# Three whole-group additions of a language-model tower computed on VectorE in place of GpSimd

## The chip, the cores and the metric

The kernel runs on one core of one Trainium2 chip. The metric is the device time of one execution in microseconds (us), the median of several runs. A profiled execution stands beside it, whose trace gives the start and the duration of every instruction.

## What is computed

4096 tokens (4 sequences of 1024), model width D = 256. Cut to what matters:

```python
h = emb_table[x] + positional_encoding
x1 = layernorm(h)                                   # enters the attention layer
xn = layernorm(x1) * n1w + n1b
q, k, v = xn @ wq + bq, xn @ wk + bk, xn @ wv + bv  # 16 heads of 16
ret = (q k^T * 0.25 * decay) v                      # causal retention, normalized per head
a = x1 + (silu(xn @ wg + bg) * gn(ret)) @ wo + bo
a = a + (silu(u) * g) @ w_out + b_out               # u, g from layernorm(a) @ w_in + b_in
hf = h + a
z = layernorm(hf)                                   # 32 experts, top 2, capacity 308
out = hf + sum over 2 experts of weight * (gelu(z @ w1 + b1) @ w2 + b2)
```

Everything is float32. Matrix products are made of three products of a high and a low part (`h` and `l` at the end of a tile's name).

## The kernel before

The 4096 tokens are 8 groups (G = 8) of 512 (J = 4 tiles of 128). After a prologue come nine steps, s = 0 to 8, and then 32 experts. Step s works on two groups at once: it does the attention of group s (`first`, steps 0 to 7) interleaved by hand with the feed-forward layer and the routing of group s - 1 (`second`, steps 1 to 8), and it prepares group s + 1 (`ahead`, steps 0 to 6). Each engine has its own program with one `step` function; the order of its lines is the order of that engine's queue, and engines meet only at semaphores. An engine that waits holds up everything behind the wait on its queue.

The tiles that the change touches are all 128 partitions of 4 x 256 float32 values, that is, one whole group:

- `hres[0..1]`: the gathered embedding rows of a group, to which the positions (`pe_tab`) are added. GpSimd gathers them with four indirect transfers (line 421, semaphore `emb_landed`); SP loads `pe_tab` (line 380, `pe_in`).
- `a[0..1]`: the normalized group (line 863), to which the output bias `row[:, 1, :]` is added and then, half by half, the attention's output (`residual`, line 1196).
- `hf`: the sum of `hres` and `a` of the group before; the feed-forward output is then added to it (`ffn_sum`, line 1177), and it goes to `out` (line 377).

In the kernel before, GpSimd does the three additions over a whole group, each in one instruction: the positions in `head` (line 436, signals `h_set`; group 0 alone is added by VectorE in line 870), the bias in `a_plus_bo` (line 456, `abo_set`), and `hres` + `a` at the head of its step (line 494, `hx_set`). Its queue in a step is: wait for the group before (`wo_taken`, `out_done`, `xt_set`, `wt_set`), add into `hf`, gather group s + 1 (it overwrites the `hres` that the addition has just read), scatter the rows of group s - 2 to the experts' slots (eight indirect transfers, line 482), `head` (wait for the gather, load the next indices in line 432, add the positions), `head_roots` (six small operations for the norm), four roots for the per-head norm (line 505), two for the routing norm (line 512), `a_plus_bo` for group s + 1, one root (line 522) and one power (line 526).

VectorE's queue in a step, as far as the change and the prediction's steps touch it: keys and routing counts, the low parts of x2 (line 1111), v with its bias (line 1117), then interleaved the gated products of the feed-forward layer (`glu`, line 1033, and `split`, line 1042), four causal masks (`mask`, line 1050, four instructions for each of the chunks c = 0 to 3), the states (lines 1061 to 1066), after the second mask and `glu(2)` the statistics of group s + 1 (`head_stats`, lines 841 and 845), later its norm (`head_norm`, line 863), the per-head norm (lines 1075 to 1083), `ffn_sum`, the low parts of xn, `gated`, `next_rows` (line 1167, it overwrites the rows that the scatters read), two evacuations of the queries of group s + 1 (line 894), the two halves of `residual` with their statistics (lines 1196 and 1200), and the choice of experts with `second_shift` (line 1215) and the counts (line 933).

TensorE makes for each chunk c the scores of the next chunk only after the mask of the present one, in `chunk`: the product of the masked scores with v waits for `sc_masked`. All matmuls are recorded under line 1339. At the end of a step it waits for both halves of `residual` (`wo_taken`) before it goes on with the keys of the next step.

The waits of the first addition of a step:

```python
wait_apart(pool, wo_taken, 2 * s)
wait_apart(pool, out_done, 16 * p)
wait_apart(pool, xt_set, 2 * p)
wait_apart(pool, wt_set, p)
pool.tensor_tensor(hf[:, :, :], hres[1 - par][:, :, :], a[1 - par][:, :, :], ALU.add).then_inc(hx_set, 1)
if ahead:
    wait_apart(pool, hx_set, s)
    gather(s + 1, 1 - par)
```

Of the kernel before, what the change touches and what calls it, by code (L numbers as in the profile page):

```python
# [10 lines left out]
ALU = mybir.AluOpType  # L11
# [3 lines left out]
P = 128  # L15
B, S, D = 4, 1024, 256
T = B * S
KD = D // P
H, HD = 16, 16
J = 4  # L20
# [63 lines left out]
def build(nc, idx, emb, consts, positions, empty, vecs, rows, wq, wk, wv, wg, wo, w_in, w_out, gate_w, gate_b, w1, b1, w2, b2,  # L84
          out, xe):
    ctx = ExitStack()
    with ctx:
# [12 lines left out]
        row = sb("row", [P, 2, D])  # L100
# [33 lines left out]
        hres = [sb(f"hres{n}", [P, J, D]) for n in range(2)]  # L134
        a = [sb(f"a{n}", [P, J, D]) for n in range(2)]
        an = sb("an", [P, J, D])
        pe_tab = sb("pe_tab", [P, J, D])
# [30 lines left out]
        hf = sb("hf", [P, J, D])  # L168
# [67 lines left out]
        qk_full, qk_taken = sem("qk_full"), sem("qk_taken")  # L236
# [54 lines left out]
        def wait(eng, s, n):  # L291

            if isinstance(n, int) and n <= 0:
                return
            eng.wait_ge(s, n)

        def wait_apart(eng, s, n):

            wait(eng, s, n)
            if not isinstance(n, int):  # L300
                eng.sem_inc(passed, 1)
# [111 lines left out]
        def _(pool):  # L413
# [11 lines left out]
            def head(g, par):  # L425
                if g == 0:
                    for j in range(J):
                        pool.wait_ge(emb_first[j], 16)
                else:
                    wait_apart(pool, emb_landed, 16 * J * g)  # L430
                if not isinstance(g, int) or g < G - 1:
                    pool.dma_start(idxg[:, :], idx[g + 1]).then_inc(idx_in, 16)
                if g == 0:
                    return
                wait_apart(pool, pe_in, 16 * (g + 1))
                pool.tensor_tensor(hres[par][:, :, :], hres[par][:, :, :], pe_tab[:, :, :],  # L436
                                   ALU.add).then_inc(h_set, 1)

            def head_roots(g, par):

# [10 lines left out]
                wait_apart(pool, va_h_set, 3 * g + 3)  # L451
                pool.tensor_tensor(r2, va_h, half[:, 0:J], ALU.pow).then_inc(r2_set, 1)

            def a_plus_bo(g, par):
                wait_apart(pool, an_set, g + 1)
                pool.tensor_tensor(a[par][:, :, :], a[par][:, :, :],
                                   row[:, 1, :].unsqueeze(1).to_broadcast([P, J, D]), ALU.add).then_inc(abo_set, 1)

            gather(0, 0)
            pool.memset(half[:, :], -0.5).then_inc(consts_set, 1)  # L460
            pool.memset(euler[:, :], float(np.e)).then_inc(consts_set, 1)
# [4 lines left out]
            head(0, 0)  # L466
            head_roots(0, 0)
            gather(1, 1)
            pool.wait_ge(xnl_set, KD)
            a_plus_bo(0, 0)  # L470

            def scatter(s):

# [12 lines left out]
            def step(s, par, first, second, ahead, seq):  # L486
                p = s - 1
                if second:

                    wait_apart(pool, wo_taken, 2 * s)  # L490
                    wait_apart(pool, out_done, 16 * p)
                    wait_apart(pool, xt_set, 2 * p)
                    wait_apart(pool, wt_set, p)
                    pool.tensor_tensor(hf[:, :, :], hres[1 - par][:, :, :], a[1 - par][:, :, :], ALU.add).then_inc(hx_set, 1)  # L494
                    if ahead:
                        wait_apart(pool, hx_set, s)
                        gather(s + 1, 1 - par)
                scatter(s)
                if ahead:
                    head(s + 1, 1 - par)  # L500
                    head_roots(s + 1, 1 - par)
                if first:
                    for c in range(J):
                        wait_apart(pool, gve_set, NN * s + c + 1)
                        pool.tensor_tensor(grst[:, H * c:H * (c + 1)], gvar[:, H * c:H * (c + 1)], half[:, 0:H],  # L505
                                           ALU.pow).then_inc(grst_set, 1)

                def root_3(i):
                    if not second:
                        return  # L510
                    wait_apart(pool, ve_3_set, 2 * p + i + 1)
                    pool.tensor_tensor(r_3[:, 2 * i:2 * i + 2], ve_3[:, 2 * i:2 * i + 2], half[:, 0:2],
                                       ALU.pow).then_inc(r_3_set, 1)

                root_3(0)
                root_3(1)
                if ahead:
                    wait_apart(pool, qk_taken, 4 * (s + 1) + 1)
                    a_plus_bo(s + 1, 1 - par)
                if first:  # L520
                    wait_apart(pool, ve_2_set, s + 1)
                    pool.tensor_tensor(r_2, ve_2, half[:, 0:J], ALU.pow).then_inc(r_2_set, 1)
                if second and s < G:
                    wait_apart(pool, dl_set, s)

                    pool.tensor_tensor(ed, euler[:, :], dl, ALU.pow).then_inc(ed_set, 1)
# [301 lines left out]
        def _(dve):  # L828
# [23 lines left out]
                return n + ahead + which  # L852

            def head_stats(g, par, n_bn):
                wait(dve, h_set, g)
                stats(hres[par], st_h, mv_h, stats_h, n_bn)

# [160 lines left out]
            def step(s, par, first, second, ahead, seq):  # L1018
# [93 lines left out]
                if first:  # L1112
                    dve.wait_ge(v_centred, 2)
                    for i in range(2):
                        wait(dve, v_full, 2 * s + i + 1)
                        for jj in range(2):
                            last = dve.tensor_tensor(own_columns(2 * i + jj, 0, 8),
                                                     bank[i][:, jj * D:(jj + 1) * D].rearrange("p (g r d) -> p g r d", g=8, r=2),
                                                     row[:, 0, :].rearrange("p (g r d) -> p g r d", g=8, r=2), ALU.add)
                        last.then_inc(v_taken, 1)  # L1120
                glu(0)
                mask(0)
                split(0)
# [66 lines left out]
                def residual(i):  # L1190
                    if not first:
                        return
                    if i == 0:
                        wait(dve, abo_set, s + 1)
                    wait(dve, wo_full, 2 * s + i + 1)
                    dve.tensor_tensor(a[par][:, 2 * i:2 * i + 2, :], bank[2 + i][:, :].rearrange("p (j d) -> p j d", j=2),
                                      a[par][:, 2 * i:2 * i + 2, :], ALU.add).then_inc(wo_taken, 1)
                    wait_apart(dve, wo_taken, 2 * s + i + 1)
                    for j in (2 * i, 2 * i + 1):
                        last = dve.bn_stats(st_2[:, j, :], a[par][:, j, :])  # L1200
                    if i == 1:
                        n_bn = bn_count(s, ahead, 1)
                        last.then_inc(bn, 1)
                        wait_apart(dve, bn, n_bn)
                        for j in range(J):
                            last = dve.bn_aggr(mv_2[:, j, :], st_2[:, j, :])
                        last.then_inc(stats_2, 1)
                        wait(dve, stats_2, s + 1)
                        dve.tensor_scalar(ve_2, mv_2[:, :, 1], EPS, None, ALU.add).then_inc(ve_2_set, 1)
# [609 lines left out]
```

## Time and profile before

| | |
|---|---|
| median of 3 runs | 1050.63 us (1050.45 to 1051.52) |
| profiled execution, its own time | 1052.91 us |
| its span, first to last instruction | 1051.1 us |
| mean granted TensorE clock | 0.986 of full speed |
| the nine steps with the prologue | about the first half of the span |
| the 32 experts | the second half |

An engine's busy time is the sum of its instructions' durations. Names in the rows: PE is TensorE, DVE is VectorE, ACT is ScalarE, POOL is GpSimd, SP is SyncE. L1050 is line 1050 of the kernel before. In a row of the timeline the first two numbers are start and duration in us; what stands in brackets at the end is how long the engine had been idle before the row, and what ended that.

### The profile page before, as it was taken

Reading aid. Unit: us, or ns where it says so; the run is one execution under the profiler, and the core shown is the slowest. Engines: PE = TensorE matmul, PEld = TensorE weight load, DVE = VectorE, ACT = ScalarE, POOL = GpSimd, SP = SyncE. Lnnn points to the kernel's source line nnn. Section 1 sums busy time; section 2 is a strip of 40 time slices with the busy share of each in tenths; the row PEclk is TensorE's granted clock in tenths of the full one; section 3 lists DMA queues with packets and bytes.
Section 4 is the critical chain, followed back from the end, with each engine's and each line's share of the span. In section 5 each row is a group of like instructions: output and inputs, shape, how many; then the busy total and the mean of one; then the engine's idle time right before and its main releaser. Section 6 shows DMA issues by size and latency. Waiting matters only on the chain.

```text
span 1051.1 us, 24238 instructions
## 1 busy us (share of the span) xinstructions
PE 983.0 (94%) x8847; PEld 878.2 (84%) x8847; DVE 821.1 (78%) x1832; ACT 564.6 (54%) x1024; POOL 578.8 (55%) x438
## 2 busy tenths in 40 slices
PE   2889999999999999998989999999999999999983
PEld 1657887878788888886739999999999999999983
DVE  4867878788787978777557888888888888988861
ACT  3435554545545455543335666666666666676641
POOL 5253567565757667544241655665556555655563
PEclk9999999999999999999989999999999999999997
DMA  8764020211111010003033567655665567655722
GB/s 262 190 161 98 13 71 23 60 42 41 61 41 51 25 55 8 31 7 104 30 120 123 164 169 207 189 170 168 202 205 166 171 186 208 171 177 173 208 61 30
DMA packets 52061, 122.04 MB, mean 116 GB/s; under 512 B 9797, under 2 KB 36223, under 8 KB 43796
## 3 DMA queue, kind: packets, MB, share of 16 engines
q1 hardware_dynamic: 32307, 101.22, 30.2%
q0 software_dynamic: 19680, 19.82, 9.9%
q8 instruction: 50, 0.82, 0.3%
q14 instruction: 24, 0.19, 0.1%
HBM read 90.60 MB, written 33.36 MB: 118 GB/s over the span
## 4 chain that ended last, share of the span: by engine, by line
PE 73%; DVE 11%; POOL 6%; issue 4%; ACT 2%; DMA 1%; POOLq 0%; SPq 0%; ACTq 0%; DVEq 0%
PE bank L1339 66%; DVE sm L1050 3%; POOL xe L482 2%; PE bank L1708 2%; PE bank L1699 2%; ACT an L592 1%; PE bank L1353 1%; DVE prodl L1042 1%; PE bank L1347 1%; POOL hres L436 1%; POOL hf L494 1%; DVE small L841 1%; POOL small L505 1%; PE bank L1677 1%; POOL xe L537 1%
## 5 line engine op out<-in xcount | busy, mean ns | idle before, releaser
L808 ACT ACTIVATE he<-bank,B 128x308 f32<-128x308 f32 x256 | 132.7, 518 | 178.8 <-PE bank L1339 174.3
L545 POOL TENSOR_TENSOR W2l<-W,W2h 128x1024 fp32r<-128x1024 f32 x31 | 97.6, 3149 | 182.8 <-ACT W2h L785 182.8
L1316 DVE CAST heh<-he 128x308 fp32r<-128x308 f32 x256 | 136.8, 534 | 66.0 <-ACT he L808 65.7
L559 POOL DMA_INDIRECT out<-yw,meta x96 | 158.3, 1649 | 36.1 <-issue 29.8
L1339 PE MATMUL bank<-xeh,W1h 128*128 128x308 f32 x512 | 163.7, 320 | 1.6 <-issue 1.6
L1339 PE MATMUL bank<-heh,W2h 128*128 128x308 f32 x512 | 157.2, 307 | 3.0 <-DVE yT L1299 3.0
L1339 PE MATMUL bank<-xel,W1h 128*128 128x308 f32 x512 | 156.6, 306 | 0.0
L1339 PE MATMUL bank<-hel,W2h 128*128 128x308 f32 x512 | 156.1, 305 | 0.0
L1339 PE MATMUL bank<-xeh,W1l 128*128 128x308 f32 x512 | 155.9, 304 | 0.0
L1339 PE MATMUL bank<-heh,W2l 128*128 128x308 f32 x512 | 155.7, 304 | 0.0
L1318 DVE TENSOR_TENSOR hel<-he,heh 128x308 fp32r<-128x308 f32 x256 | 122.7, 479 | 8.8
L505 POOL TENSOR_TENSOR small<-small,half 128x16 f32<-128x16 f32 x32 | 94.0, 2939 | 42.8 <-DVE small L1077 42.8
L1339 PEld LDWEIGHTS bank<-xeh,W1h 128*128 128x128 f32 x512 | 97.3, 190 | 4.0 <-issue 3.0
L1339 PEld LDWEIGHTS bank<-heh,W2h 128*128 128x128 f32 x512 | 96.5, 189 | 4.3 <-DVE yT L1299 3.5
L1339 PEld LDWEIGHTS bank<-xel,W1h 128*128 128x128 f32 x512 | 97.6, 191 | 0.2 <-issue 0.2
L1339 PEld LDWEIGHTS bank<-xeh,W1l 128*128 128x128 f32 x512 | 97.2, 190 | 0.0
L1339 PEld LDWEIGHTS bank<-heh,W2l 128*128 128x128 f32 x512 | 96.8, 189 | 0.0
L1339 PEld LDWEIGHTS bank<-hel,W2h 128*128 128x128 f32 x512 | 96.5, 188 | 0.0
L1050 DVE TENSOR_TENSOR sm<-bank,const 128x512 f32<-128x512 f32 x128 | 79.5, 683 | 19.9 <-PE bank L1339 19.4
L1286 DVE TENSOR_TENSOR W1l<-W,W1h 128x1024 fp32r<-128x1024 f32 x64 | 77.9, 1219 | 3.8 <-ACT W1h L779 3.8
L779 ACT ACTIVATE W1h<-W 128x1024 fp32r<-128x1024 f32 x64 | 67.0, 1050 | 8.6 <-DMA W<-w 8.6
L1339 PE MATMUL bank<-x2h,Winh 128*128 128x512 f32 x160 | 66.7, 417 | 1.1 <-issue 1.1
(245 smaller groups left out, 2375.6 us busy)
## 6 DMA issues: line engine op xcount, KB each, us to landing
W<-w SPq DMA_DIRECT2D x64, 1024.0 KB, 5.7
xe<-pl SPq DMA_DIRECT2D x1, 10062.0 KB
xr<-xe SPq DMA_DIRECT2D x32, 314.4 KB
pe_tab<-positions SPq DMA_DIRECT2D x8, 512.0 KB, 4.6
out<-hf SPq DMA_DIRECT2D x8, 512.0 KB, 3.2
out<-yw,meta POOLq DMA_INDIRECT x96, 6.7
Win<-w_in SPq DMA_DIRECT2D x1, 1364.0 KB
xe<-pl,slot POOLq DMA_INDIRECT x64
```

The lines of the kernel that those rows point to most:

```text
L482: pool.indirect_dma_start(xe, bass.IndirectOffsetOnAxis(ap=slot[:, 2 * j + k:2 * j + k + 1], axis=0), pl[:, j, k, :], None, bounds_check=E ...
L505: pool.tensor_tensor(grst[:, H * c:H * (c + 1)], gvar[:, H * c:H * (c + 1)], half[:, 0:H], ALU.pow).then_inc(grst_set, 1)
L545: pool.tensor_tensor(W2l[b][:, t, :], W2[:, t, :], W2h[b][:, t, :].bitcast(f32), ALU.subtract).then_inc(w2l_also, 1)
L559: pool.indirect_dma_start(out, bass.IndirectOffsetOnAxis(ap=meta[b][0:SR[j], j, 0:1].bitcast(i32), axis=0), yw[b][0:SR[j], j, :], None, co ...
L779: act.activation(W1h[b][:, k, :], W1[:, k, :], ACT.Copy).then_inc(w1h_set, 1)
L808: act.activation(he[:, m % 2, :], bank[m % 4][:, 0:C], ACT.Gelu, bias=B1_col(e, m)).then_inc(h1_taken, 1)
L1050: dve.tensor_tensor(sm[:, q, :, :], bank[q][:, :].rearrange("p (h n) -> p h n", h=4), causal.unsqueeze(1).to_broadcast([P, 4, P]), ALU.mul ...
L1286: dve.tensor_tensor(W1l[b][:, k, :], W1[:, k, :], W1h[b][:, k, :].bitcast(f32), ALU.subtract).then_inc(w1l_set, 1)
L1316: dve.tensor_copy(heh[b][:, m, :], he[:, m % 2, :]).then_inc(heh_set, 1)
L1318: dve.tensor_tensor(hel[b][:, m, :], he[:, m % 2, :], heh[b][:, m, :].bitcast(f32), ALU.subtract).then_inc(hel_set, 1)
L1339: return pe.matmul(o, l, r, start=start, stop=stop, skip_group_check=loose)
L1699: ins = pe.transpose(bank[4 + k][:, j * SP_:(j + 1) * SP_], xr[b][:, j, k * P:(k + 1) * P], const[0:SP_, K_ID:K_ID + SP_])
```

## The change

The addition of the positions leaves `head` on GpSimd and stands at the head of `head_stats` on VectorE, with the two waits for the gather and the table. The addition of the output bias leaves `a_plus_bo` (which goes away, with its wait for the queries of the next group) and stands ahead of the first half of `residual`, in the step of its own group and no longer in the step before. The addition into `hf` leaves the head of GpSimd's step and stands on VectorE behind v and ahead of the first gated product; it keeps the waits for `wo_taken` and `out_done`. GpSimd still waits for `hx_set` before it gathers.

```diff
--- before.py
+++ after.py
@@ -430,11 +430,6 @@
                     wait_apart(pool, emb_landed, 16 * J * g)
                 if not isinstance(g, int) or g < G - 1:
                     pool.dma_start(idxg[:, :], idx[g + 1]).then_inc(idx_in, 16)
-                if g == 0:
-                    return
-                wait_apart(pool, pe_in, 16 * (g + 1))
-                pool.tensor_tensor(hres[par][:, :, :], hres[par][:, :, :], pe_tab[:, :, :],
-                                   ALU.add).then_inc(h_set, 1)
 
             def head_roots(g, par):
 
@@ -451,11 +446,6 @@
                 wait_apart(pool, va_h_set, 3 * g + 3)
                 pool.tensor_tensor(r2, va_h, half[:, 0:J], ALU.pow).then_inc(r2_set, 1)
 
-            def a_plus_bo(g, par):
-                wait_apart(pool, an_set, g + 1)
-                pool.tensor_tensor(a[par][:, :, :], a[par][:, :, :],
-                                   row[:, 1, :].unsqueeze(1).to_broadcast([P, J, D]), ALU.add).then_inc(abo_set, 1)
-
             gather(0, 0)
             pool.memset(half[:, :], -0.5).then_inc(consts_set, 1)
             pool.memset(euler[:, :], float(np.e)).then_inc(consts_set, 1)
@@ -466,8 +456,6 @@
             head(0, 0)
             head_roots(0, 0)
             gather(1, 1)
-            pool.wait_ge(xnl_set, KD)
-            a_plus_bo(0, 0)
 
             def scatter(s):
 
@@ -487,11 +475,6 @@
                 p = s - 1
                 if second:
 
-                    wait_apart(pool, wo_taken, 2 * s)
-                    wait_apart(pool, out_done, 16 * p)
-                    wait_apart(pool, xt_set, 2 * p)
-                    wait_apart(pool, wt_set, p)
-                    pool.tensor_tensor(hf[:, :, :], hres[1 - par][:, :, :], a[1 - par][:, :, :], ALU.add).then_inc(hx_set, 1)
                     if ahead:
                         wait_apart(pool, hx_set, s)
                         gather(s + 1, 1 - par)
@@ -514,9 +497,6 @@
 
                 root_3(0)
                 root_3(1)
-                if ahead:
-                    wait_apart(pool, qk_taken, 4 * (s + 1) + 1)
-                    a_plus_bo(s + 1, 1 - par)
                 if first:
                     wait_apart(pool, ve_2_set, s + 1)
                     pool.tensor_tensor(r_2, ve_2, half[:, 0:J], ALU.pow).then_inc(r_2_set, 1)
@@ -852,6 +832,9 @@
                 return n + ahead + which
 
             def head_stats(g, par, n_bn):
+                wait(dve, emb_landed, 16 * J * g)
+                wait(dve, pe_in, 16 * (g + 1))
+                dve.tensor_tensor(hres[par][:, :, :], hres[par][:, :, :], pe_tab[:, :, :], ALU.add).then_inc(h_set, 1)
                 wait(dve, h_set, g)
                 stats(hres[par], st_h, mv_h, stats_h, n_bn)
 
@@ -1118,6 +1101,10 @@
                                                      bank[i][:, jj * D:(jj + 1) * D].rearrange("p (g r d) -> p g r d", g=8, r=2),
                                                      row[:, 0, :].rearrange("p (g r d) -> p g r d", g=8, r=2), ALU.add)
                         last.then_inc(v_taken, 1)
+                if second:
+                    wait(dve, wo_taken, 2 * s)
+                    wait(dve, out_done, 16 * p)
+                    dve.tensor_tensor(hf[:, :, :], hres[1 - par][:, :, :], a[1 - par][:, :, :], ALU.add).then_inc(hx_set, 1)
                 glu(0)
                 mask(0)
                 split(0)
@@ -1191,6 +1178,9 @@
                     if not first:
                         return
                     if i == 0:
+                        wait(dve, an_set, s + 1)
+                        dve.tensor_tensor(a[par][:, :, :], a[par][:, :, :],
+                                          row[:, 1, :].unsqueeze(1).to_broadcast([P, J, D]), ALU.add).then_inc(abo_set, 1)
                         wait(dve, abo_set, s + 1)
                     wait(dve, wo_full, 2 * s + i + 1)
                     dve.tensor_tensor(a[par][:, 2 * i:2 * i + 2, :], bank[2 + i][:, :].rearrange("p (j d) -> p j d", j=2),
```

## Rows read from the trace of the kernel before

**Rows 1.** The page, part 1: busy us, share of the span, instructions of each engine.

```profile
PE 983.0 (94%) x8847; PEld 878.2 (84%) x8847; DVE 821.1 (78%) x1832; ACT 564.6 (54%) x1024; POOL 578.8 (55%) x438
```

**Rows 2.** Instructions by line: duration ns min/median/max, first and last start, shape.

```profile
L436 POOL TENSOR_TENSOR hres<-hres,pe_tab x7: 2373/2412/2439, 27.8 to 396.1; 128x1024 f32<-128x1024 f32 x7
...
L456 POOL TENSOR_TENSOR a<-a,row x8: 2357/2360/2377, 22.7 to 426.2; 128x1024 f32<-128x1024 f32 x8
...
L494 POOL TENSOR_TENSOR hf<-hres,a x8: 2351/2395/2399, 80.9 to 491.9; 128x1024 f32<-128x1024 f32 x8
```

**Rows 3.** VectorE's timeline, steps 3 and 4, around the statistics of the next group.

```profile
219.12 3.63 DVE L1042 TENSOR_TENSOR prodl<-su,prodh 128x512 fp32r<-128x512 f32 x1
...
277.75 0.68 DVE L1042 TENSOR_TENSOR prodl<-su,prodh 128x512 fp32r<-128x512 f32 x1
...
281.57 1.41 DVE L841 BATCH_NORM_STATS2 small<-hres 128x6 f32<-128x256 f32 x4 [2.46 <-POOL hres L436]
```

**Rows 4.** TensorE's timeline, masked products of chunks 1 and 2 in steps 1, 3, 4.

```profile
104.08 1.06 PE L1339 MATMUL bank<-sm,vz 128*32 128x128 f32 x32
...
110.09 1.06 PE L1339 MATMUL bank<-sm,vz 128*32 128x128 f32 x32
...
220.54 1.06 PE L1339 MATMUL bank<-sm,vz 128*32 128x128 f32 x32
...
227.96 1.08 PE L1339 MATMUL bank<-sm,vz 128*32 128x128 f32 x32 [1.06 <-DVE sm L1050]
...
279.18 1.06 PE L1339 MATMUL bank<-sm,vz 128*32 128x128 f32 x32
...
286.21 1.08 PE L1339 MATMUL bank<-sm,vz 128*32 128x128 f32 x32 [0.83 <-DVE sm L1050]
```

**Rows 5.** TensorE's waits from 85 to 500 us: total us, times, longest.

```profile
PE bank L1339 <- DVE sm L1050: 4.0, 5, 1.1
```

**Rows 6.** Instructions by line, as rows 2: a subtraction in the experts.

```profile
L1286 DVE TENSOR_TENSOR W1l<-W,W1h x64: 1217/1218/1226, 532.9 to 1004.4; 128x1024 fp32r<-128x1024 f32 x64
```

**Rows 7.** VectorE's timeline, step 4: the first gated product.

```profile
269.03 0.75 DVE L1033 SCALAR_TENSOR_TENSOR su<-bank,vec,su 128x512 f32<-128x512 f32 x1 [2.11 <-PE bank L1339]
```

**Rows 8.** GpSimd's timeline, step 4: first and last gather, last scatter.

```profile
263.25 1.11 POOL L421 DMA_INDIRECT hres<-emb,idxg  x1 [0.28 <-POOL hf L494]
...
267.20 0.94 POOL L421 DMA_INDIRECT hres<-emb,idxg  x1 [0.30 <-issue]
...
277.54 0.98 POOL L482 DMA_INDIRECT xe<-pl,slot  x1 [0.30 <-issue]
```

**Rows 9.** The tile hres: its gathers' landing; GpSimd's timeline behind step 1's gathers.

```profile
DMA to landing us min/median/max: 3.0/4.2/5.6
...
97.37 0.59 POOL L432 DMA_DIRECT2D idxg<-idx  x1 [8.97 <-DMA hres<-emb,idxg]
```

**Rows 10.** VectorE's timeline, step 4: the two halves of the residual.

```profile
310.15 0.69 DVE L1196 TENSOR_TENSOR a<-bank,a 128x512 f32<-128x512 f32 x1 [0.27 <-PE bank L1339]
310.88 0.75 DVE L1200 BATCH_NORM_STATS2 small<-a 128x6 f32<-128x256 f32 x2
...
312.69 0.69 DVE L1196 TENSOR_TENSOR a<-bank,a 128x512 f32<-128x512 f32 x1 [1.05 <-PE bank L1339]
```

**Rows 11.** Instructions by line, as rows 2: two small operations on VectorE.

```profile
L1215 DVE SCALAR_TENSOR_TENSOR small<-small x8: 154/154/2350, 80.9 to 488.9; 128x4 f32<-128x4 f32 x8
...
L933 DVE TENSOR_TENSOR oacc<-oacc,osg x7: 191/192/1686, 145.4 to 492.6; 128x32 bf16<-128x32 bf16 x7
```

**Rows 12.** TensorE's timeline, step 0 and step 1: three waits.

```profile
27.66 0.50 PE L1339 MATMUL bank<-xnh,Wkh 128*128 128x512 f32 x1 [0.52 <-DVE Wgl L882]
...
36.88 1.10 PE L1588 MATMUL bank<-const,kT 128*128 128x128 f32 x8 [0.54 <-DVE kT L894]
...
85.47 1.06 PE L1566 MATMUL bank<-const,an 128*128 128x128 f32 x8 [1.18 <-DVE kT L894]
```

**Rows 13.** VectorE's timeline, the prologue: centring of the value weights.

```profile
23.23 2.38 DVE L908 SCALAR_TENSOR_TENSOR Wv<-small,Wv 128x512 f32<-128x512 f32 x1
```

## The prediction

> **What bounds the kernel now.** The page's first part comes first: TensorE is busy nearly all the time, VectorE and GpSimd less [rows 1]. That is an average, so I went on to the chain that ended last, in order of time. In the experts it runs along TensorE's matmuls alone, and the change touches nothing there. In the nine steps it leaves TensorE once per step, just ahead of a causal mask (line 1050), and passes through one of the additions that the change moves. The groups of lines give the price of these: 2.4 us each on GpSimd, 7, 8 and 8 times [rows 2].
>
> VectorE's timeline shows two forms of that detour. In steps 2, 4 and 6 (step 4 is shown; step 6 has less of it) VectorE stands idle for 2.46 us until GpSimd has added the positions [rows 3]. GpSimd is late because its queue holds, in this order, the hf addition, four gathers, eight scatters, an index load and the position addition, back to back. In steps 3 and 5 the position addition starts while VectorE does line 1042's subtraction, whose two inputs lie in SBUF; that takes 3.63 us where it takes 0.68 elsewhere [rows 3]: it ends just after GpSimd's instruction.
>
> What reaches TensorE is read from its own timeline, from one chunk's masked product (sm) to the next. In step 1, where it waits for no mask, the pitch is 110.09 - 104.08 = 6.01 us. Step 3 has 7.42 and step 4 has 7.03 [rows 4]. So TensorE loses 1.41 us in a step of the one form, 1.02 in one of the other. The list of waits gives 4.0 us in five waits [rows 5], a little less, since its idle time starts only when the modelled end of the previous matmul is past.
>
> **The change, part by part.** It removes 23 additions from GpSimd's queue and puts 23 into VectorE's. The same shape (128x1024, two inputs in SBUF) takes VectorE 1.22 us in line 1286, 64 times within 9 ns [rows 6]. I use 1.22 for all three; the ends are 1.22 and GpSimd's own 2.4.
>
> *Residual (hf).* It now stands ahead of the first gated product of line 1033. There VectorE idles for 2.11 us, waiting for TensorE [rows 7], so 1.22 us is hidden; without that cover it would cost 1.22 us a step. VectorE waits there for its own wo_taken and for an output transfer of the step before, both long past. But the four gathers wait for this addition, and the scatters, the index load and the roots queue behind the gathers on GpSimd. Now hf ends at 263.25 - 0.28 = 262.97; on VectorE it ends at 269.03 - 2.11 + 1.22 = 268.14, 5.2 us later. The last gather thus starts at 267.20 + 5.17 = 272.4 [rows 8]. Gathers landed 3.0 to 5.6 us after their issue [rows 9], so at 275.4 to 278.0. VectorE wants them at 281.57 - 2.46 = 279.11: just in time, by 1 to 4 us. The scatters end some 5 us later; line 1167, which overwrites their source, comes only towards the end of the step, so that costs nothing.
>
> *Positions.* VectorE no longer waits for GpSimd. In the first form it starts its statistics at 279.11 + 1.22, so 1.2 us earlier than now; in the second it regains 3.63 - 0.68 = 2.95 and pays 1.22, so 1.7 us. Both exceed what TensorE loses at the mask (1.02 and 1.41), with 0.2 to 0.3 us left. So TensorE's pitch becomes 6.01 and the time beyond that goes back unused. Steps 2 and 4 give 2 x 1.02, steps 3 and 5 give 2 x 1.41, and step 6, by what the list of waits leaves for it (4.0 - 2 x 0.83 - 2 x 1.06 = 0.2, and again 0.2 for the modelled end), 0.4. **Sum 5.2 us.**
>
> *Output bias.* It now stands between two query evacuations and the first residual addition of line 1196. VectorE idles there 0.27 and 1.05 us [rows 10]; the addition and the wait for its own semaphore (0.04, the gap ahead of line 1200) need 1.26 of 1.32. Hidden, with 0.06 to spare; if it fits by a tenth less, it costs 0.1 in each of six steps. I take nothing, and up to 1 us in the range.
>
> *Step 1.* No positions wait, but GpSimd's hf addition holds up line 1215, a tiny operation with two SBUF inputs: 2.35 us where it takes 0.15 [rows 11]. TensorE idles 1.18 us behind it [rows 12]. The stall goes with the addition: **1.2 us**. The positions' 1.22 us there is paid out of a mask that is early by about that much.
>
> *The start and step 0.* Line 908 takes 2.38 us beside the first bias addition [rows 13]; it falls to about 0.7, the price of 128x512 in rows 3. TensorE idles 0.52 and 0.54 us for what follows it [rows 12]: between nothing and 1.7, I take **1.1**. In step 0 VectorE and TensorE take turns, with little cover, and the position addition is new work there: between 0 and 1.22, I take **1.2 lost**.
>
> *Step 8.* Line 933 takes 1.69 us beside hf and 0.19 elsewhere [rows 11]. The two subtractions behind it also wait for ScalarE; of 0 to 1.5 us I take **0.3**.
>
> The total is 5.2 + 1.2 + 1.1 - 1.2 + 0.3 = 6.6 us. The profiled execution (1052.91, its span 1051.1 and 1.8 around it) would become 1046.3; it lies 2.3 above the median of the runs. Against the median, 1050.63 - 6.6 = **1044.0 us**.
>
> *A rule weighed.* Five of the new position additions run while GpSimd issues scatters of 0.98 us, which read their indices from SBUF. The subtraction at 277.75 with two SBUF inputs overlaps such an issue and takes 0.68 us, no more than elsewhere [rows 3, 8]; so I add nothing. The Trainium skill (SBUF — State Buffer, Who interferes with whom) says that a VectorE instruction with two SBUF inputs contends with a GpSimd instruction that reads SBUF, and that the later one fully blocks. By that rule, taken at its word, the gain would be about 1.7 us and not 6.6 (the second rival).
>
> **The rivals.**
> 1. *The gathers land late (slower).* VectorE is in order, and the wait for the gathers now stands ahead of the masks on its queue. In step 1 GpSimd waited 8.97 us behind the last issue [rows 9], 9.9 from its start, while another large transfer ran. Were it so in steps 2 to 6, they would land at 272.4 + 9.9 = 282.3 and the statistics start at 283.5 and not 281.57: 1.9 us worse in the first form, some 0.5 less in the second, 3 x 1.9 + 2 x 1.4 = 8.5 in all, less the 1.2 of step 1: about 1058 us. It eats the gain from a landing of 6.7 us on, and gives a loss from 8 us on. Against it: 5.6 at most in the list, and little but gathers and scatters moves in those stretches. Chance 0.05.
> 2. *Scatter issues block the position additions.* Each of five would wait for the rest of an issue, at most 0.98: 4.9 less, 1048.9 us, no measurable change. For it: the stalls of rows 3 and 11 are of this kind. Against it: the 0.68 us just named. Chance 0.08.
> 3. *VectorE is the bound.* All three additions would count, 3 x 1.22 = 3.66 a step, against 2.46 (three steps) or 2.95 (two) regained: 3 x 1.20 + 2 x 0.71 = 5.0 us slower, 1055.6. For it: VectorE has almost no gap from the third mask to the end of a step. Against it: the idle 2.11 and 1.32 us just where two of the three are put. The Trainium skill (Perfetto Trace Analysis, Optimizing Scalar/DVE Operations) says that with VectorE saturated, handing work to another engine may make sense, which speaks against taking it back. Chance 0.05.
> 4. *Half of it.* The covers of 0.06 and 0.2 us don't hold, and 0.5 us is lost in each of six steps: about 1047. Chance 0.08.
>
> **How the numbers follow.** The forecast has 0.70; 0.04 are left for no change from a cause I don't see. A measurement of this kernel can tell some 0.2%, 2.1 us, from no change. Faster by more than that: the forecast and rival 4 with a little of rival 2, 0.80. Within it: most of rival 2 and the rest, 0.11. Slower: rivals 1 and 3 less a little, 0.09. The range goes down by 2 us, to 1042.0 (the start regains its 1.7, step 8 its 1.5, step 0 costs less), and up to rival 2, 1048.9; rivals 1 and 3 are left out. The forecast's own range is 1042.0 to 1046.0.
>
> **What would show it.** Right: TensorE's pitch from the second to the third masked product is 6.0 us in steps 2 to 6; line 1042 takes 0.68 us every time and line 1215 0.15; the new additions take 1.2 us; the gathers start about 5 us later and VectorE doesn't idle ahead of the position addition; VectorE's second residual addition still waits for TensorE. Wrong: an idle time ahead of the position addition that a gather ends (rival 1), position additions well over 1.2 us beside scatters (rival 2), TensorE waiting longer than now for line 1196 or for the first gated product (rivals 3 and 4).

## The result and the profile after

The changed kernel took 1042.28 us (median of 6 runs, 1039.04 to 1045.35), beside 1050.95 for the kernel before on the same chip (6 runs, 1050.45 to 1052.08). The ratio is 0.9913, 95% interval 0.9899 to 0.9926: a gain of 9.1 us, 7.8 to 10.6. Forecast were 6.6 us and 1044.0. By the ratio, 1050.63 becomes 1041.5, half a microsecond under the low end of the forecast's own range. The profiled execution took 1039.04 us, its span 1037.2.

The page of the changed kernel, part 1, columns as in [rows 1]:

```profile
PE 975.9 (94%) x8847; PEld 873.7 (84%) x8847; DVE 833.2 (80%) x1855; ACT 564.8 (54%) x1024; POOL 526.6 (51%) x415
```

GpSimd lost 23 instructions and 52 us of busy time, VectorE gained 23 and only 12. The new additions and the subtraction of old line 1042, by line (columns as in [rows 2]):

```profile
L837 DVE TENSOR_TENSOR hres<-hres,pe_tab x7: 1215/1215/1216, 45.8 to 387.4; 128x1024 f32<-128x1024 f32 x7
...
L1107 DVE TENSOR_TENSOR hf<-hres,a x8: 1218/1218/1221, 87.7 to 485.9; 128x1024 f32<-128x1024 f32 x8
...
L1182 DVE TENSOR_TENSOR a<-a,row x8: 1215/1219/1220, 73.0 to 472.2; 128x1024 f32<-128x1024 f32 x8
...
L1025 DVE TENSOR_TENSOR prodl<-su,prodh x40: 680/683/694, 93.3 to 501.9; 128x512 fp32r<-128x512 f32 x40
```

They take 1.22 us, and no split takes 3.63 us any more. The list of TensorE's waits from 85 to 500 us began with 4.0 us for the mask [rows 5]. It now begins with:

```profile
PE bank L1329 <- DVE osum L1253: 1.2, 1, 1.2
PE bank L1329 <- DVE a L1186: 1.2, 6, 0.2
```

TensorE's masked products of chunks 1 and 2 in steps 3 and 4, which answer [rows 4]:

```profile
215.57 1.06 PE L1329 MATMUL bank<-sm,vz 128*32 128x128 f32 x32
...
221.58 0.62 PE L1329 MATMUL bank<-sm,vz 128*32 128x128 f32 x16
...
272.61 1.06 PE L1329 MATMUL bank<-sm,vz 128*32 128x128 f32 x32
...
278.62 1.06 PE L1329 MATMUL bank<-sm,vz 128*32 128x128 f32 x32
```

The pitch is 6.01 us in both forms, where it was 7.42 and 7.03. VectorE's timeline in step 4 shows all three covers (compare [rows 3, 7, 10]):

```profile
260.39 1.22 DVE L1107 TENSOR_TENSOR hf<-hres,a 128x1024 f32<-128x1024 f32 x1
262.46 0.75 DVE L1016 SCALAR_TENSOR_TENSOR su<-bank,vec,su 128x512 f32<-128x512 f32 x1 [0.86 <-PE bank L1329]
...
272.45 1.22 DVE L837 TENSOR_TENSOR hres<-hres,pe_tab 128x1024 f32<-128x1024 f32 x1
273.70 1.41 DVE L821 BATCH_NORM_STATS2 small<-hres 128x6 f32<-128x256 f32 x4
...
302.18 1.22 DVE L1182 TENSOR_TENSOR a<-a,row 128x1024 f32<-128x1024 f32 x1
303.43 0.69 DVE L1186 TENSOR_TENSOR a<-bank,a 128x512 f32<-128x512 f32 x1
...
305.07 0.69 DVE L1186 TENSOR_TENSOR a<-bank,a 128x512 f32<-128x512 f32 x1 [0.16 <-PE bank L1329]
```

Behind the residual VectorE still waits 0.86 us for TensorE (forecast 2.11 - 1.22 = 0.89), behind the bias 0.16 (forecast 0.06). The position addition starts without any idle time, so the gathers had landed. GpSimd's timeline shows when they were issued:

```profile
261.89 1.11 POOL L421 DMA_INDIRECT hres<-emb,idxg  x1 [9.21 <-DVE hf L1107]
...
265.83 0.95 POOL L421 DMA_INDIRECT hres<-emb,idxg  x1 [0.30 <-issue]
...
277.14 0.64 POOL L432 DMA_DIRECT2D idxg<-idx  x1
```

Counted from the last residual addition of step 3 (254.47 before, 248.04 after), the first gather is 13.85 - 8.78 = 5.1 us later; 5.2 were forecast [rows 8].

The two profiled spans differ by 13.9 us, 4 to 5 more than the medians. Windows at three places of the kernel before show why (PEclk is the granted clock):

```profile
70.20:73.20 3.00, 3.00 (x9) 2.32 (x8) 1.73 (x3) 0.25 (x1) 0.25 (x1) 0.50 0.70 156
550.90:554.90 4.00, 4.00 (x16) 3.84 (x16) 0.80 (x2) 0.77 (x2) 0.00 (x0) 0.51 0.97 276
1022.70:1025.70 3.00, 3.00 (x12) 3.00 (x13) 0.00 (x0) 0.00 (x0) 2.36 (x2) 0.50 0.46 59
```

And the same places in the changed kernel:

```profile
69.20:72.20 3.00, 2.98 (x13) 2.45 (x14) 2.12 (x3) 0.87 (x2) 0.00 (x0) 1.00 0.65 140
540.00:544.00 4.00, 4.00 (x22) 3.33 (x21) 1.51 (x4) 1.09 (x3) 0.00 (x0) 0.81 0.87 246
1010.40:1013.40 3.00, 3.00 (x22) 2.99 (x23) 0.43 (x2) 0.52 (x1) 2.39 (x2) 1.00 0.48 62
```

0.50 is the lower of the clock's two levels, 1.2 GHz. Ahead of each place TensorE had been idle: 2.40 us in step 0, 4.2 to 4.8 at the first expert, 2.65 in the last. The idle times are the same in both kernels, or nearly so, but the clock fell in some executions and not in others. So the reference execution carried a cost that the forecast hadn't priced and that no edit had put there.

### The profile page after: what moved, and what is told of

It is laid out like the page before. It is cut to its first block, busy times and chain, and to the rows that moved or that the text cites. A ratio compares the mean times of both kernels' runs of the same rounds, so it can differ in the third digit from the quotient of the medians.

```text
span 1037.2 us, 24230 instructions
## 1 busy us (share of the span) xinstructions
PE 975.9 (94%) x8847; PEld 873.7 (84%) x8847; DVE 833.2 (80%) x1855; ACT 564.8 (54%) x1024; POOL 526.6 (51%) x415
## 4 chain that ended last, share of the span: by engine, by line
PE 86%; DVE 5%; POOL 2%; ACT 2%; issue 2%; DMA 1%; SPq 0%; POOLq 0%; ACTq 0%; DVEq 0%
PE bank L1329 78%; PE bank L1698 2%; PE bank L1689 2%; ACT an L572 1%; DVE sm L1033 1%; POOL small L488 1%; PE bank L1337 1%; PE bank L1556 1%; PE bank L1578 1%; POOL xe L517 1%; PE bank L1667 1%; DVE a L1186 1%; PE bank L1343 1%; PE bank L1640 1%; DMA Gw<-gate_w 0%
## 5 line engine op out<-in xcount | busy, mean ns | idle before, releaser
L470 POOL DMA_INDIRECT xe<-pl,slot x56 | 59.6, 1064 | 25.9 <-issue 16.5
```

Of the source, the lines that this page charges most:

```text
L470: pool.indirect_dma_start(xe, bass.IndirectOffsetOnAxis(ap=slot[:, 2 * j + k:2 * j + k + 1], axis=0), pl[:, j, k, :], None, bounds_check=E ...
```

## The experiments

Each ran beside the kernel before, on the same chip. The medians of the latter were 1051.03 (1049.26 to 1056.31) beside the first four, 1051.44 (1049.44 to 1057.21) beside the next four and 1050.04 (1049.14 to 1052.22) beside the last four.

**The changed kernel again** (no edit).

> The changed kernel again, unaltered, for a second profile and more times. Theory A (the gain is 6.6 to 7 us of waits removed, and what comes on top is TensorE's granted clock, which falls in some executions and not in others): the times lie 5 to 12 us under the kernel before, and a profile with a lower mean clock than the first profile's 0.991 shows slow matmuls of about 0.6 us in step 0's queries or at the start of the experts, while the gain over steps 2 to 8 stays at 5.5 to 6.5 us. Theory B (the extra gain is work of the change, too): the profile repeats the first one within 0.5 us at the end of each step, and the times stay within 1 us of 1039.

Measured: 1041.08 us, ratio 0.9906 (0.9888 to 0.9923). The two measurements agree within their intervals: 9.1 and 9.9 us. The profile fell on a run at a mean clock of 0.986 (span 1041.9 us, where the first profile of the same kernel has 1037.2), and shows the granted clock at 0.61 from 69 to 72 us and at 0.50 from 540 to 543 us. So one and the same kernel moves by 4 to 5 us with its clock, as theory A has it.

**The positions alone.**

```diff
-                pool.tensor_tensor(hres[par][:, :, :], hres[par][:, :, :], pe_tab[:, :, :], ...
+                dve.tensor_tensor(hres[par][:, :, :], hres[par][:, :, :], pe_tab[:, :, :], ...
```

> Only the positions are added by VectorE; the residual (hf) and the bias stay on GpSimd. Theory A: TensorE's wait at the mask of chunk 2 goes in steps 2 to 6 (5.2 us), step 1 keeps line 1215's stall (nothing gained there), the start regains about 0.5 and step 0 loses 1.2: 4 to 5 us faster than before, 1046. Rival (most of the gain needs hf off GpSimd's queue): under 2 us faster.

Measured: 1044.56 us, ratio 0.9942 (0.9927 to 0.9957), 6.1 us faster. TensorE's waits for the mask are gone in this profile too. Steps 2 to 6, from one second residual addition to the next, take 287.12 us; they take 292.67 before and 286.89 with all three parts. Most of the change is this one part.

**The residual alone.**

```diff
-                    pool.tensor_tensor(hf[:, :, :], hres[1 - par][:, :, :], a[1 - par][:, :, :], ...
+                    dve.tensor_tensor(hf[:, :, :], hres[1 - par][:, :, :], a[1 - par][:, :, :], ...
```

> Only hf is added by VectorE; positions and bias stay on GpSimd. Theory A: the gathers start 5.2 us later, the scatters queue behind them, and GpSimd's position addition with them, so VectorE's statistics start some 5.5 us later in steps 2 to 6 (at about 287 where it was 281.6): 5 x 5 = about 25 us slower, less 1.2 of step 1: 1073 to 1077. Rival (the queue has room, the scatters don't delay the positions): within 2 us of before.

Measured: 1081.31 us, ratio 1.0284 (1.0266 to 1.0302): 30 us slower, more than the 22 to 26 expected. Its lists of waits, of VectorE and of TensorE, from 85 to 500 us:

```profile
DVE small L836 <- POOL hres L436: 36.2, 5, 7.5
...
PE bank L1491 <- DVE state L1061: 21.7, 5, 4.6
```

The later gathers push GpSimd's position addition behind eight scatters, and VectorE waits up to 7.5 us for it. The 30 us are not these waits alone: behind each of TensorE's five long waits the granted clock fell, the mean over the stretches of steps 2 to 6 is 0.94 to 0.95 where the kernel before has 1.00, and the whole run's is 0.971. The residual's part pays only because the positions have left that queue.

**The bias alone.**

```diff
-                pool.tensor_tensor(a[par][:, :, :], a[par][:, :, :], row[:, 1, :] ...
+                        dve.tensor_tensor(a[par][:, :, :], a[par][:, :, :], row[:, 1, :] ...
```

> Only the output bias is added by VectorE; positions and hf stay on GpSimd. Theory A: hidden in the 1.32 us in which VectorE waits for TensorE in residual; line 908's stall at the start goes (0 to 1 us): 0 to 1 us faster. Rival (the cover of 0.06 us does not hold): 0.3 to 1.2 us lost in each of seven steps, 2 to 8 us slower.

Measured: 1050.0 us, ratio 0.9991 (0.9977 to 1.0005). It is hidden; the waits for the mask stand as they were:

```profile
PE bank L1332 <- DVE sm L1040: 4.1, 5, 1.1
```

**Fillers for the clock, at three places, in both kernels.** Matmuls into a free bank, whose results nobody reads:

```diff
                     if not second:
-                        keep_busy(5, 2)
+                        keep_busy(5, 4)
...
-            keep_busy(4, 14)
+            keep_busy(4, 19)
...
+                        if m == MF // 2:
+                            wait(pe, h1_taken, MF * e + 2)
+                            keep_busy(1, 2)
```

> The changed kernel with more filler matmuls on TensorE at three places where it idles and where, in some profiles, the granted clock fell to half afterwards: two more ahead of step 0's per-head norm (idle 2.40 us), five more ahead of the first expert (idle 4.2 to 4.8 us), two in the last expert (idle 2.65 us). No result depends on them. Theory A (the change itself is worth about 8 us, the rest of the measured 9 to 10 us is a clock that fell oftener in the runs of before): the slow stretches at these three places go, the time falls by 1 to 3 us to 1038.5 to 1040.5, and the runs spread less. Theory B (the whole 9 to 10 us is the change; the clock has nothing to do with it): no difference from the changed kernel, 1041 to 1042.

> The kernel before with the same filler matmuls. Theory A: it loses its slow stretches too, 3 to 5 us, and comes to 1046 to 1048, so that the filled pair differs by 8.0 us, give or take 0.5. Theory B: 1050 to 1051, and the filled pair differs by 9 to 10 us.

Measured: 1038.77 us (1038.42 to 1039.55) for the changed kernel and 1049.38 (1047.02 to 1051.91) for the one before. The first half of theory A held: the changed kernel gained 2.3 to 3.5 us and its spread fell to 1.1 us. The second half missed: the pair differs by 10.6 us, not 8.0, a little beyond theory B's 9 to 10. But the filled kernel before gained only 2.1 us and still had a mean clock between 0.990 and 0.994; its two runs at 0.994 lie 8.7 us above the changed kernel's five. Its profile has one stretch at the lower level left, in the last routing, behind three idle times of 0.74, 0.41 and 0.69 us.

The runs up to there whose mean clock is on record, at the clocks that both kernels show, say the same. The last row takes a run of the kernel before from beside the last four experiments:

| mean granted clock | kernel before | changed kernel | difference |
|---|---|---|---|
| 0.986 | 1053.16 (3 runs) | 1044.36 (4) | 8.8 |
| 0.988 | 1051.35 (9) | 1042.64 (2) | 8.7 |
| 0.990 | 1050.15 (11) | 1041.49 (1) | 8.7 |
| 0.991 | 1049.52 (1) | 1039.60 (5) | 9.9 |

Over the first three rows a thousandth of mean clock goes with some 0.7 us, in either kernel. The last row, with five of the changed kernel's twelve runs, doesn't fit this. So the table puts the change at 8.7 to 10 us and doesn't single out 8.7, on which the next expectation builds.

**Fillers at four places**, the last routing too:

```diff
                 features(0)
+                keep_busy(4, 1, 320)
                 token_logits(0)
                 keep_busy(4, 1)
+                keep_busy(4, 1, 128)
                 features(1)
+                keep_busy(4, 1, 320)
                 token_logits(1)
```

> The kernel before, filled as before at three places and now also in the last routing (three short fillers of 128 to 320 columns, where TensorE idles 0.74, 0.41 and 0.69 us and several profiles show the lower clock right after). Theory A (apart from the clock the change is worth 8.0 to 8.7 us: 8.7 is what separates the two kernels at equal mean clock over all runs so far): the spread shrinks, the mean clock goes to 0.994 in most runs, and the median falls to 1046.5 to 1047.7. Theory B (the filled pair's 10.6 us is the change itself): it stays near 1049.4.

> The changed kernel with the same fillers at the four places. Both theories: 1038.3 to 1039.0, hardly different from three places, as its profile there had no stretch at the lower clock left. Theory A: 8.0 to 8.7 us below the filled kernel before. Theory B: 10 us or more below it.

Measured: 1047.19 us (1046.28 to 1048.19) before, 1038.44 (1037.73 to 1039.27) changed: 8.75 us apart. Neither profile has a stretch at the lower level from 70 us to the last expert. That is theory A, at the upper edge of its bounds: the change is worth about 8.75 us. As single runs scatter by 1.5 to 2 us, this is good to about 1 us; that the 9.1 and 9.9 us of the unfilled kernels are more because of the clock is likely and not shown to the tenth. The filled changed kernel has the lowest median here: ratio 0.9884 (0.9869 to 0.9899) to the kernel before.

As the profiles of this pair have the same mean clock (0.993), they show where the time went. First masked product of step 0 (TensorE), and second residual addition of steps 0, 1 and 6 (VectorE), in the filled kernel before:

```profile
44.26 1.08 PE L1339 MATMUL bank<-sm,vz 128*32 128x128 f32 x32 [0.35 <-DVE sm L1050]
...
77.81 0.69 DVE L1196 TENSOR_TENSOR a<-bank,a 128x512 f32<-128x512 f32 x1 [0.18 <-PE bank L1339]
...
137.03 0.69 DVE L1196 TENSOR_TENSOR a<-bank,a 128x512 f32<-128x512 f32 x1 [1.06 <-PE bank L1339]
...
429.77 0.69 DVE L1196 TENSOR_TENSOR a<-bank,a 128x512 f32<-128x512 f32 x1 [1.05 <-PE bank L1339]
```

And in the filled changed kernel:

```profile
41.50 1.08 PE L1329 MATMUL bank<-sm,vz 128*32 128x128 f32 x32 [0.35 <-DVE sm L1033]
...
76.06 0.69 DVE L1186 TENSOR_TENSOR a<-bank,a 128x512 f32<-128x512 f32 x1
...
133.45 0.69 DVE L1186 TENSOR_TENSOR a<-bank,a 128x512 f32<-128x512 f32 x1 [0.16 <-PE bank L1329]
...
420.62 0.69 DVE L1186 TENSOR_TENSOR a<-bank,a 128x512 f32<-128x512 f32 x1 [0.15 <-PE bank L1329]
```

Step 0 from there on is 33.55 against 34.56 us, step 1 is 59.22 against 57.39, steps 2 to 6 are 292.74 against 287.17.

**Positions and residual, without the bias.** The edit is the change without its second part.

```diff
+            def a_plus_bo(g, par):
+                wait_apart(pool, an_set, g + 1)
+                pool.tensor_tensor(a[par][:, :, :], a[par][:, :, :], row[:, 1, :] ...
```

> The changed kernel with the output bias left on GpSimd. Theory A (the bias is worth only what the stall of the value weights' centring in the prologue costs, of which 0.4 to 1.2 us survive step 0): 0.4 to 1.2 us slower than the changed kernel, about 1042 to 1043, and that centring back at 2.4 us. Theory B (the bias is hidden everywhere): within 0.3 us of the changed kernel.

Measured: 1043.94 us, ratio 0.9925 (0.9902 to 0.9949). That is 1.7 us behind the changed kernel's first measurement and 2.9 behind its second, more than either theory said; but four of its six runs had a mean clock of 0.987. The centring of the value weights is back at 2.38 us. Its direction supports theory A; the size isn't settled by it. In its profile steps 1 to 6 take 344.42 us, in the first profile of the changed kernel 344.28: in these steps the bias is worth some 0.1 us.

**A GpSimd addition that nobody reads**, in the changed kernel:

```diff
+                wait_apart(pool, unread_set, g - 1)
+                pool.tensor_tensor(unread[:, :, :], const[:, 0:D].unsqueeze(1).to_broadcast([P, J, D]),
+                                   row[:, 1, :].unsqueeze(1).to_broadcast([P, J, D]), ALU.add).then_inc(unread_set, 1)
```

> The changed kernel with one GpSimd addition of the same shape (128x1024, two inputs in SBUF) put back where the positions stood in its queue, into a tile that nobody reads: no semaphore ties it to VectorE. Theory A (part of what the change gives back is contention, not order): line 1025's subtraction beside it takes 2 to 3 us again instead of 0.68, the later masks come up to 1.6 us later, and the kernel is 2 to 10 us slower than the changed one. Theory B (only the order and the waits mattered): no difference, as GpSimd has time to spare.

Measured: 1045.41 us, ratio 0.9938 (0.9916 to 0.9959); 3 to 4 us slower than the changed kernel by the medians, and 5.3 to 5.4 between runs at the same mean clock (0.990 and 0.991). The timelines of GpSimd and VectorE in step 3, and a line of TensorE's list of waits:

```profile
223.41 2.40 POOL L437 TENSOR_TENSOR unread<-const,row 128x1024 f32<-128x1024 f32 x1
...
223.89 2.48 DVE L1031 TENSOR_TENSOR prodl<-su,prodh 128x512 fp32r<-128x512 f32 x1
```

```profile
PE bank L1335 <- DVE su L1022: 3.5, 5, 0.8
```

No semaphore joins the two, and yet the subtraction takes 2.48 us and ends 0.56 us after GpSimd's instruction. The later gated products are late for it, and TensorE waits for these. So a part of what the change gives back is contention, not order: theory A.

**Step 0's statistics later**, in the filled changed kernel:

```diff
-                if ahead:
+                if ahead and second:
                     head_stats(s + 1, 1 - par, bn_count(s, ahead, 0))
                 next_state(1)
                 mask(2)
                 split(2)
+                if ahead and not second:
+                    head_stats(s + 1, 1 - par, bn_count(s, ahead, 0))
```

> The changed kernel, filled at four places, with step 0's positions and statistics moved behind the third mask. Theory A (step 0 pays because the addition stands ahead of a mask that TensorE waits for): TensorE's wait for that mask goes back from 1.06 to 0.45 us and the time falls by 0.4 to 0.8 us. Theory B (step 0 pays for VectorE's work wherever it stands, since the norm of the next group is late too): no gain, or up to 1 us lost, with a longer wait for an.

Measured: 1038.86 us (1038.66 to 1039.49): no gain. TensorE's timeline, third and fourth masked product and the transposes behind them:

```profile
50.50 1.08 PE L1331 MATMUL bank<-sm,vz 128*32 128x128 f32 x32 [0.45 <-DVE sm L1033]
...
56.78 1.08 PE L1331 MATMUL bank<-sm,vz 128*32 128x128 f32 x32 [1.06 <-DVE sm L1033]
...
68.93 1.09 PE L1645 MATMUL bank<-const,ret 128*128 128x128 f32 x8 [1.28 <-DVE ret L1066]
```

The third product's wait is back at 0.45 us, as theory A said, but the long wait has only moved to the fourth. So step 0 pays for VectorE's work in either place, as theory B has it. Its reason, a late norm of the next group, isn't seen: the transposes of the tile `an` wait 0.5 us with and without the move.

**The residual later**, in the filled changed kernel:

```diff
                 mask(0)
                 split(0)
+                if second:
+                    wait(dve, wo_taken, 2 * s)
+                    wait(dve, out_done, 16 * p)
+                    dve.tensor_tensor(hf[:, :, :], hres[1 - par][:, :, :], a[1 - par][:, :, :], ...
                 glu(1)
```

> The changed kernel, filled at four places, with the addition into hf moved behind the first mask and its split: about 6.3 us later in step 3, into idle time of VectorE (1.58 us), so that only the gathers behind it are later. Theory A (the gathers have 1 to 4 us of room and no more): the position addition now waits for a gather 2 to 5 us, TensorE loses 1.6 to 4.4 us in each of six steps, 10 to 27 us slower than without the move. Theory B (the gathers land long before they are wanted): no difference.

Measured: 1063.8 us, ratio 1.0124 (1.0108 to 1.0139); 25 us slower than without the move. VectorE's position addition of step 3, and its list of waits from 85 to 500 us:

```profile
225.53 1.23 DVE L837 TENSOR_TENSOR hres<-hres,pe_tab 128x1024 f32<-128x1024 f32 x1 [2.91 <-DMA hres<-emb,idxg]
```

```profile
DVE hres L837 <- DMA hres<-emb,idxg: 15.4, 6, 3.8
```

Theory A: issued 6.3 us later, the gathers are awaited for up to 3.8 us. The first rival's wait is real, though made here by a late issue and not by a slow landing; the change as made stays clear of it by a few microseconds. The run doesn't price the gathers alone: GpSimd's roots, which queue behind gathers and scatters, are late too, and VectorE waits 10.2 us for them at line 1066, up to 2.1 at a time, which the filled changed kernel doesn't.

## Why the prediction missed

The mechanism was the forecast one, and a late gather costs time, as the first rival feared. The sum was too small: step 1 above all, where the additions of the positions were put at nothing and the stall beside hf at 1.2 us, and which gave 1.8. By its own steps, each measured as said in brackets:

| term | forecast us | measured us |
|---|---|---|
| start, up to the first masked product (42.58 to 41.19, first profiles; see below) | -1.1 | -1.4 |
| step 0 (filled pair) | +1.2 | +1.0 |
| step 1 (filled pair) | -1.2 | -1.8 |
| steps 2 to 6 (filled pair) | -5.2 | -5.6 |
| step 7 (filled pair, 56.24 to 56.12) | 0 | -0.1 |
| step 8, up to the first routing transposes (filled pair, 35.06 to 34.68) | -0.3 | -0.4 |
| sum | -6.6 | -8.3 |

Of the filled pair's 8.75 us some 0.5 stay unassigned. The start is the least certain row: the first masked product comes at 42.54 to 44.26 us in three profiles of the kernel before, filled or not, and at 41.19 to 42.34 in four of the changed one; their means differ by 1.5. In the filled pair itself it is 2.76 us, since there a subtraction of line 882 takes 3.37 us beside group 1's positions; its rows then come to 9.7 us, against 8.9 between its two spans, so some 0.8 us went the other way behind the last row.

- *Step 1* is the term that failed most: 1.2 forecast, 1.8 measured. Forecast was one stall, line 1215 beside hf, worth TensorE's wait of 1.18 us. There is a second. From VectorE's and TensorE's timelines of the kernel before:

```profile
98.44 2.01 DVE L1066 TENSOR_TENSOR state<-stmp,const 128x64 f32<-128x64 f32 x1
...
122.85 0.39 PE L1339 MATMUL bank<-Wouth,prodh 128*128 128x256 f32 x1 [0.33 <-DVE prodh L1042]
```

  Line 1066 takes 0.23 us elsewhere in that step; here it stands beside the position addition (97.99 to 100.36). VectorE is late from then on, and TensorE waits 0.33 us for a split near the end of the step. The forecast said that positions cost or give nothing in step 1. With the positions alone that wait is gone and the 1.18 us one is still there; with the residual alone, and with all three, both are gone. The step takes 59.25 us before, 58.87 with the positions alone, 57.40 with the residual alone and 57.39 with all three. So the stall beside hf was worth 1.5 us and not 1.2, and the one beside the positions 0.4 and not nothing. The second is a matter of timing: with the bias alone the position addition happens to begin at another moment, no instruction of that step is held up by it, and the step takes 58.84 us.
- *The start.* The forecast put the stall down to the bias alone. The prologue has two, here in the kernel before and then in the changed one:

```profile
28.84 1.96 DVE L882 TENSOR_TENSOR Wvl<-Wv,Wvh 128x512 fp32r<-128x512 f32 x1
```

```profile
23.35 0.69 DVE L891 SCALAR_TENSOR_TENSOR Wv<-small,Wv 128x512 f32<-128x512 f32 x1
...
28.06 0.68 DVE L865 TENSOR_TENSOR Wvl<-Wv,Wvh 128x512 fp32r<-128x512 f32 x1
```

  Line 908 [rows 13] stands beside the bias, line 882 beside group 1's positions. With the bias alone neither of them is slow, and yet the first masked product came no earlier (42.72): the stall beside the positions had moved on to line 909 (919 in the kernel before), whose two subtractions take 5.39 us there and 3.06 before. With the positions alone the product came at 41.61, although the stall beside the bias stayed. So, as far as single profiles can tell, the start's gain comes from the positions for the most part, and the forecast's 1.1, priced by the other stall, was near by luck.
- *Steps 2 to 6, step 0, step 8.* Right in kind and nearly in size: a pitch of 6.01 us, and the positions alone give 5.55 of the 5.6 to 5.8 us of steps 2 to 6; TensorE's third wait in step 0 longer by 0.61, no stall of the residual or the bias. The covers held with 0.86 and 0.16 us left, so rivals 3 and 4 fell; no gather was awaited, so rival 1 fell.
- *The scatters (rival 2).* Every new addition took 1.22 us, beside scatter issues too. The Trainium skill (SBUF — State Buffer, Who interferes with whom) says "Issue order, not op shape, decides who blocks." The unread addition, begun first, agrees with it (2.48 us against 0.68). A scatter issue that was first didn't hold VectorE up, so the gain of 1.7 us worked out from the rule didn't come. And the kernel before contradicts it: the subtraction of 3.63 us in step 3 began at 219.12 [rows 3], 0.66 us ahead of GpSimd's position addition, and was held up all the same, while the addition took its usual time:

```profile
219.78 2.41 POOL L436 TENSOR_TENSOR hres<-hres,pe_tab 128x1024 f32<-128x1024 f32 x1
```

  The subtraction ended 0.56 us after the addition, as in the run with the unread one. The index load just ahead of the addition (219.16) isn't what held it: with the positions alone a split begins as close to one (331.18 and 331.23) and takes 0.68 us. What decides which of the two is held stays open.
- *The range.* Its low end took in 2 us for the start, steps 0 and 8, and nothing for step 1. It had no term for the granted clock either, which moves single runs of this kernel by several microseconds and the two measurements of the changed kernel by 1.2.

## What to carry to other kernels

Before pricing a moved instruction, list every instruction on the other engine that takes longer than its own kind while this one runs: each is a stall that goes with it, also where the engine behind seems early, as it may come back as a small wait much later. Such a stall falls on whatever the engine runs at that moment, so a small shift puts it on another instruction: look for it in several profiles. A part that loses alone may win with another: here the residual cost 30 us while the positions stood behind it in the same queue. And look at the granted clock of the reference execution stretch by stretch: a few filler matmuls in TensorE's idle stretches were worth some 3 us more and brought the spread of the runs from 5 or 6 us to 1.5.

## What the runs showed of the hardware

It was not expected that the contention also runs the other way. In step 3 of the changed kernel, GpSimd's timeline and VectorE's:

```profile
214.44 1.24 POOL L470 DMA_INDIRECT xe<-pl,slot  x1 [0.30 <-issue]
215.99 1.50 POOL L470 DMA_INDIRECT xe<-pl,slot  x1 [0.30 <-issue]
...
215.41 1.22 DVE L837 TENSOR_TENSOR hres<-hres,pe_tab 128x1024 f32<-128x1024 f32 x1
```

A scatter issue takes 0.98 to 1.03 us elsewhere in that step. The one at 215.99 began while the addition ran (to 216.63) and took 0.52 longer; the one at 214.44 began during a split (214.14 to 214.82) and took 0.26 longer. The addition itself, begun during an issue, took its usual 1.22 us, and in step 4 an issue at 272.31, begun just ahead of the addition at 272.45, took 0.98. So between an issue and one of VectorE's instructions the second was delayed, but only when it was the issue; between a whole-group addition on GpSimd and a subtraction on VectorE with both inputs in SBUF it was VectorE's instruction that was held, also when it began first.

The clock was the other surprise. It fell after an idle time of 2.40 us in some executions and not in others of the same kernel, and in the last routing behind three idle times below 0.75 us. Which of these idle times bring it down in a given execution stays open.
